# A batch of row-maximum products moved between a slot's first score product and its product with V

### What is the reference?

```python
xn = _layernorm(x, axis=-1)
x = x + attn(xn, W_attn, W_proj, w_std, w_rec) + ffn(xn, gate_w, up_w, down_w, ...)

# attn: heads of 24 + 8 features, the 8 swapped between Q and K where w_rec > 0.1
scores = einsum('bhqd,bhkd->bhqk', Q, K) / sqrt(D)
scores = where(causal, scores, -inf)
out = einsum('bhqk,bhkd->bhqd', softmax(scores), V)     # then W_proj
```

### Which lines change?

In `slot` of the TensorE program the batches of the search are issued right after the first score product of the next pair, ahead of the product with V and the second score product; before, they came behind all three. This holds for every slot with a search. The batches, their waits and the programs of the other engines are the same.

```diff
                 if scored:
                     score_step(it, n + 1, 0)
+                for c in batches_at(k, it == 0 and ahead == 1) if base else ():
+                    pe_search(pe, base, c)
                 if n >= PV_LAG:
                     product_step(it, n - PV_LAG)
                 if scored:
                     score_step(it, n + 1, 1)
-                for c in batches_at(k, it == 0 and ahead == 1) if base else ():
-                    pe_search(pe, base, c)
                 if base and k == END_SLOT + 1:
                     pe_turn(pe, base)
```

### What did one profiled run look like?

One profiled execution on the slowest core, in us unless ns is written; L12 is line 12 of the kernel. 1 busy time (PEld: TensorE's weight loads), 2 busy tenths in 40 slices (PEclk: granted clock), 3 DMA queues, 4 the chain that ended last, 5 costly groups with the idle time before them and its releaser, 6 DMA issues. The chain is left out here.

```text
span 2714.5 us, 47802 instructions
## 1 busy us (share of the span) xinstructions
PE 2553.1 (94%) x19401; PEld 1144.9 (42%) x19424; DVE 1787.7 (66%) x2020; ACT 1498.7 (55%) x2705; POOL 1061.5 (39%) x658
## 2 busy tenths in 40 slices
PE   3899999999997899999999999999999999999788
PEld 1344444444443344444444444444444444434233
DVE  6634434444544777878778778778787787785565
ACT  3522222222222567777777777777777777767343
POOL 0000000000003455556556555565565565556453
PEclk9999999999998999999999999999999999999899
DMA  7310110011014221221212212212212112112554
GB/s 273 110 69 20 49 69 31 34 65 47 19 65 83 69 66 49 67 53 53 73 41 59 80 37 61 72 44 67 55 51 72 49 52 81 37 48 88 172 160 149
DMA packets 168581, 192.57 MB, mean 71 GB/s; under 512 B 93580, under 2 KB 112524, under 8 KB 168364
## 3 DMA queue, kind: packets, MB, share of 16 engines
q1 hardware_dynamic: 164016, 177.84, 22.1%
q10 hardware_dynamic: 4348, 11.69, 1.4%
HBM read 113.67 MB, written 75.43 MB: 70 GB/s over the span
## 5 line engine op out<-in xcount | busy, mean ns | idle before, releaser
L1375 ACT ACTIVATE probs<-scores_out 128x512 f32<-128x512 f32 (+3 forms) x2304 | 1229.2, 560 | 544.9 <-PE scores_out L1131 376.6
L1080 POOL TENSOR_TENSOR probs_low<-probs 128x1024 f16<-128x1024 f32 (+1 forms) x576 | 957.5, 1664 | 776.4 <-ACT probs L1375 776.2
L974 DVE TENSOR_REDUCE row_max<-search 128x2 f32<-128x1024 f32 x840 | 988.7, 1220 | 223.3 <-PE search L942 222.9
L1131 PE MATMUL scores_out<-q_sb,k_sb 97*64 97x512 f16 (+3 forms) x4608 | 809.5, 371 | 71.1 <-ACT probs L1375 46.4
L1160 PE MATMUL scores_out<-probs,v_sb 128*64 128x512 f32 (+1 forms) x2304 | 605.5, 584 | 0.0
L1131 PEld LDWEIGHTS scores_out<-q_sb,k_sb 97*64 97x64 f16 x4608 | 272.3, 108 | 659.4 <-ACT probs L1375 488.7
L1172 PE MATMUL scores_out<-probs,v_parts 128*64 128x512 bf16 (+2 forms) x2304 | 351.9, 360 | 0.0
L340 PE MATMUL gate_up_ps<-xt_part,gate_up 128*128 128x512 f16 x1536 | 341.4, 381 | 3.6 <-ACT gate L438 2.2
L1172 PE MATMUL scores_out<-probs_low,v_parts 128*64 128x512 f16 (+2 forms) x1152 | 230.6, 350 | 0.0
L340 PEld LDWEIGHTS gate_up_ps<-xt_part,gate_up 128*128 128x128 bf16 x1536 | 147.7, 98 | 185.1 <-issue 8.5
L606 DVE SCALAR_TENSOR_TENSOR fuse<-gate_up_ps,up_scale,gate 128x512 f32<-128x512 f32 x96 | 72.1, 751 | 190.7 <-PE gate_up_ps L340 182.8
(11 more groups left out here) (147 smaller groups left out, 1941.5 us busy)
## 6 DMA issues: line engine op xcount, KB each, us to landing
out_scratch<-out_sb SPq DMA_DIRECT2D x120, 256.0 KB
qk_scratch<-qk_part SPq DMA_DIRECT2D x128, 128.0 KB, 2.1
v_scratch<-v_rows SPq DMA_DIRECT2D x32, 512.0 KB, 2.6
v_sb<-v_scratch SPq DMA_DIRECT2D x16, 1024.0 KB, 11.1
attn_part<-qk_scratch SPq DMA_DIRECT2D x30, 512.0 KB
k_sb<-qk_scratch SPq DMA_DIRECT2D x96, 128.0 KB, 2.6
q_sb<-qk_scratch SPq DMA_DIRECT2D x48, 224.0 KB, 3.8
x_sb<-in_x SPq DMA_DIRECT2D x8, 1024.0 KB, 14.7
```

The source lines that it names most:

```text
L974: ins = nc.vector.reduce_max(row_max[:, lo:lo + 2, j], banks, AX.X)
L1080: nc.gpsimd.tensor_tensor(probs_low[:, buf, 0:width], probs[:, n % NP_BUF, 0:width], probs_high[:, n % NP_BUF, 0:width, 1], ALU.subtract)\
L1131: mm = nc.tensor.matmul(bank[h:h + 2 * D, 0:width], k_sb[s][0:ROWS + 1, j * P + h:j * P + h + 2 * D], q_sb[s][0:ROWS + 1, i * QT + q0:(i + ...
L1375: nc.scalar.activation(probs[:, n % NP_BUF, col:col + width], scores[m % BANKS][:, 0:width], ACT.Exp, scale=EXP_SCALE).then_inc(exp_done, 1)
```

### How fast was the old version?

| | us |
|---|---|
| median of 3 runs | 2712.04 (2711.25 to 2717.26) |
| the profiled execution | 2716.32 |
| its span | 2714.5 |
| TensorE matmul busy | 2553.1 (94%) |
| VectorE busy | 1787.7 (66%) |
| ScalarE busy | 1498.7 (55%) |
| GpSimd busy | 1061.5 (39%) |

### What happened to the run time?

The edit hardly moved the run time (+0.40%).

The changed kernel takes 2724.57 us (median of 6), the kernel before 2716.14 us in the same comparison: ratio 1.0040, 95% interval 1.0029 to 1.0051. It is slower by 8.4 us between the medians and by some 11 us by the ratio (interval 8 to 14 us), where 28 us were forecast.

A forecast was written before the change was run, and what follows sets the result against it. A loop through ScalarE, with TensorE nearly full, was taken to set the 2.84 us period, growing by 0.12 us: 2712 + 36 - 8 = 2740 us, range 2704 to 2776 for 8 in 10.

The forecast's parts named there:

- The length of the new loop: Full-width period, new order: ScalarE loop with search and V product added takes about 2.96 us, 0.12 us more.
- A loop with ScalarE closes at just that length: Old kernel's two-slot period: 0.43 + 1.21 + 0.10 + 1.10 = 2.84 us through ScalarE, with TensorE nearly full.
- The count of periods: Loops over pairs: some 20 of 36 periods a head full-width, 15 heads, 300 x 0.12 = 36 us lost.
- The narrow products: Where the pair is narrow, the search fills the second score product's 0.41 us wait on ScalarE; 8 us back.
- its case for the other side: 240 narrow periods give back 0.2 us each, full ones lose only 0.06: near 2682 us; faster 0.17.

### Why was the prediction right in its direction and about three times too large?

The main cause is the one that the prediction named. With the search and the product with V between the two score products of a slot, the second score product is issued later, its exponential and the one behind it end later, and the first score product of the next search slot waits for them. Take a full-width period: two slots, one with a search and one without, from one half-precision product with V to the next, with all blocks 512 queries wide. It grew from 2.847 to 2.923 us. With the exponentials over half of their columns the new order ran it in 2.847 us, and with the reductions halved instead it stayed at 2.922 us. So ScalarE holds it, and not VectorE. The loss of a steady head, 0.53 us, fell to 0.09 us when the exponentials were halved in both orders. The order itself costs TensorE nothing in these periods (2.841 us against 2.845 with exponentials and reductions both halved), and the new order was then the faster one, 2662.9 against 2676.0 us.

What failed is the size. The prediction let 20 full-width periods a head lose 0.12 us each, 36 us in all, and counted 8 us back behind the narrow products. The runs show ten losses of 0.076 us a head, a gain of 0.23 us a head elsewhere, and nothing back behind the narrow products.

Point by point:

- **The length of the new loop.** The prediction summed 0.43 us to the exponentials, 1.21 us for two of them, 0.10 us to the next score product, 0.22 us for it, 0.35 us for the search and 0.65 us for the product: 2.96 us. The changed kernel shows 0.43 + 1.08 + 0.06 + 0.34 + 0.32 + 0.69 = 2.92 us. The terms that failed partly cancel. Two exponentials that are ready back to back take 1.08 us, and not two quarters of a row of four, 2.42 us, that waits had stretched; and the 0.10 us held TensorE's own search beside the 0.06 us of the release. On the other side the score product needs 0.34 us, not 0.22, before the search starts.
- **"A loop with ScalarE closes at just that length".** The prediction took the kernel before to be held by ScalarE at 2.84 us, so that all of the new loop's excess would be lost. It was not: with the exponentials halved in the old order the full-width period stayed at 2.845 us, and with the reductions halved besides too. TensorE itself needs that time. With the measured 1.08 and 0.06 us the old loop through ScalarE is 0.43 + 1.08 + 0.06 + 1.10 = 2.67 us, some 0.18 us under it. So of the 0.25 us by which the new loop is longer, 0.18 us went into slack, and 0.076 us a period were lost, not 0.12.
- **The count of periods: the step that failed most.** The prediction took 20 full-width periods a head, 300 in all. In the trace a head has ten losses of 0.07 to 0.08 us: six full-width periods, three pairs of periods around a narrow product (below), and one period near the end of the search. Where the next scores lie on the diagonal, TensorE has more to do itself and the two orders are within 0.025 us. Around the conversion of V (0.1 us a head), and at the two ends of the search, the new order gains a little. Ten at 0.076 us, less some 0.23 us, leave 0.53 us a head, 8 us in 15 heads.
- **The narrow products.** Behind the product of the narrower pairs on the diagonal, the prediction saw the second score product wait 0.41 us on ScalarE, and counted 8 us back for filling that wait; its case for the other side gave 48 us back. There was nothing to give back: the two periods on both sides of a narrow product went from 5.686 to 5.762 us, the whole loss of one full-width period. Of the two, ScalarE holds the first in the new order, as above, and VectorE the second. From the start of a search it takes 0.43 us to the first reduction, 2.36 us for the two reductions of a slot, and 0.05 us to the search that waits for them: 2.84 us. VectorE set the pace there in the kernel before already: with the exponentials halved in the old order the two periods stayed at 5.683 us, and with the reductions halved besides they fell to 5.472. So the wait on ScalarE that the profile names was real and cost nothing, because VectorE released the search behind it at the same moment. In the new order the period behind the narrow product fell from 2.839 to 2.590 us with the reductions halved, and with the exponentials halved too to 2.510.

The ledger: forecast 36 - 8 = 28 us; measured 8.4 us between the medians, and 7.7 us between the two traces in the phase that the change touches.

One open end: with the exponentials halved in both orders the old one is still ahead by 4 us (2703.07 against 2707.03, with intervals that overlap). In the two traces the first head (2.5 us) and the fifteenth (2.2 us) lose more than the 13 between them (1.2 us), and the last gains 3.0. What holds the first and the fifteenth stays open.

### What carries over to other kernels?

Moving work between two products that feed another engine moves the second one's result later by that work: close every loop through the other engines anew, in both orders, and compare it with what TensorE needs by itself; only what stands out over the longest loop is lost. Here TensorE and VectorE both needed 2.84 us a period in the old order, and ScalarE 2.67, so the new loop of 2.92 us cost 0.08 and not 0.25. A wait that a profile names is worth filling only down to the next loop: behind the narrow products VectorE's stood at the same place. Take the pace of an engine from a stretch in which it had work ready, not from a merged row that does not show the waits inside it.

### What did the runs show of the hardware?

- One exponential of 128 x 512 takes 0.60 us, two in a row 1.08 to 1.09 us: the second starts about 0.49 us after the first. Of 128 x 256, one takes 0.38 us and two take 0.66 us. ("ScalarE: Activation LUTs" of the Trainium skill, section What ACT_TABLE_LOAD costs, says that back-to-back ACTIVATEs overlap by about 93 ns; the rows, 0.60 + 0.60 - 1.08, agree within some 30 ns.)
- The total that the weight loads of score products wait on ScalarE fell with the change, from 214.8 to 173.2 us between 1600 and 2400 us of the two traces, while ScalarE became what holds the period. A sum of waits counts waits that run beside other work; where the period closes has to be followed row by row.
